# Cross attention: where ScalarE copies the next head's mixed weights

## What was changed

In units with preparation for the next turn, ScalarE's `copy_mixed` moves from the end of unit 1 to its start, ahead of the wait for the unit's transposes, the copy of the transposed weights and the two exponentials. The copies of the queries in units 2 and 4 stay where they were.

```diff
             def turn(t, q, before, after):
                 for n in range(U):
+                    if after and n == PROJECT_AT[0]:
+                        copy_mixed(t + 1, 1 - q, BANKS[0])
                     act.wait_ge(turned, t * U + n + 1)
                     act.activation(pT[:, n % 2, :, :].rearrange("p j s -> p (j s)"), ps[:, 2 + n % 2, :], ACT.Copy)\
                         .then_inc(pT_ready, 1)
...
                         exps(t, n + 2)
                     elif after:
                         exps(t + 1, n + 2 - U)
-                    if after and n in PROJECT_AT:
+                    if after and n in PROJECT_AT[1:]:
                         j = PROJECT_AT.index(n)
-                        if j == 0:
-                            copy_mixed(t + 1, 1 - q, BANKS[0])
-                        else:
-                            copy_q(t + 1, 1 - q, j - 1, BANKS[j])
+                        copy_q(t + 1, 1 - q, j - 1, BANKS[j])
```

## The program it belongs to

```python
x = _layernorm(x + _L1_xattn_ref(x, ctx_1024, mask_BxS2_bf1, L1_xattn_Wq, L1_xattn_Wk, L1_xattn_Wv, L1_xattn_Wo), axis=-1)
...
q = (text_hidden @ Wq).reshape(B, T_text, N_HEADS, HEAD_DIM).transpose(0, 2, 1, 3)
k = (vision_tokens @ Wk).reshape(B, T_vis, N_KV_HEADS, HEAD_DIM).transpose(0, 2, 1, 3)
v = (vision_tokens @ Wv).reshape(B, T_vis, N_KV_HEADS, HEAD_DIM).transpose(0, 2, 1, 3)
k = jnp.repeat(k, GROUPS, axis=1)
v = jnp.repeat(v, GROUPS, axis=1)
scores = jnp.einsum('bhtd,bhsd->bhts', q, k) / scale
...
attn = jax.nn.softmax(scores, axis=-1)
...
out = jnp.einsum('bhts,bhsd->bhtd', attn, v)
out = out.transpose(0, 2, 1, 3).reshape(B, T_text, N_HEADS * HEAD_DIM)
return out @ Wo
```

## Baseline

| | |
|---|---|
| median of three runs | 1885.48 us |
| profiled execution | 1893.28 us, span 1891.5 us |
| TensorE matmuls busy | 1738.3 us (92%) |
| VectorE busy | 1246.6 us (66%) |
| ScalarE busy | 1008.1 us (53%) |
| granted TensorE clock, mean | 0.973 |

### Profiler output for the unedited kernel

How to read it: one execution, slowest core, us unless ns; L and a number is a source line. 1 busy time by engine, 2 the same in 40 slices (tenths; PEclk the granted TensorE clock), 3 DMA queues, 4 the chain that set the end, 5 groups by cost and what they waited for, 6 DMA issues and landing times. The chain is left out here.

```text
span 1891.5 us, 29233 instructions
## 1 busy us (share of the span) xinstructions
PE 1738.3 (92%) x9804; PEld 1215.0 (64%) x9804; DVE 1246.6 (66%) x3267; ACT 1008.1 (53%) x2326; POOL 129.7 (7%) x121
## 2 busy tenths in 40 slices
PE   6799999999999999999999756999999899999897
PEld 3577667667776776776677644555554567767654
DVE  5788888888888888888888666222224554544535
ACT  5677777677777777777777344111112344444411
POOL 1001001100101110011101000000000000000000
PEclk8999999999999999999999787999999999999999
DMA  2101110110111011111101101133231100000010
GB/s 92 34 13 30 40 28 19 35 40 16 29 37 41 10 32 41 17 29 36 40 14 18 21 34 40 50 97 88 86 97 42 42 28 15 14 28 0 20 42 31
DMA packets 136436, 69.25 MB, mean 37 GB/s; under 512 B 110064, under 2 KB 118768, under 8 KB 136048
## 3 DMA queue, kind: packets, MB, share of 16 engines
q1 hardware_dynamic: 136304, 67.51, 13.9%
HBM read 60.06 MB, written 7.41 MB: 36 GB/s over the span
## 5 line engine op out<-in xcount | busy, mean ns | idle before, releaser
L448 PE MATMUL ps<-xT,w_in 128*128 128x512 f32 x512 | 232.7, 603 | 12.4 <-DMA w_in<-in_w_in 7.3
L1592 PE MATMUL ps<-xT,m_w 128*128 128x512 f32 x400 | 182.6, 600 | 1.1 <-ACT xT L157 1.1
L448 PEld LDWEIGHTS ps<-xT,w_in 128*128 128x128 f32 x512 | 95.5, 193 | 117.9 <-issue 110.5
L999 DVE SCALAR_TENSOR_TENSOR conv<-raw,conv_cur,conv 128x1020 f32<-128x1020 f32 (+2 forms) x96 | 122.4, 1276 | 43.5 <-ACT conv L757 41.2
L1629 ACT ACTIVATE m_sg<-ps 128x512 f32<-128x512 f32 x50 | 29.9, 597 | 222.2 <-PE ps L1592 222.2
L1672 DVE TENSOR_TENSOR m_mid<-ps,m_weight 128x512 f32<-128x512 f32 x44 | 30.4, 692 | 165.4 <-PE ps L1592 165.4
L1592 PEld LDWEIGHTS ps<-xT,m_w 128*128 128x128 f32 x400 | 76.9, 193 | 77.2 <-issue 74.8
L476 PE MATMUL ps<-w_z,xT 128*128 128x256 f32 x512 | 123.6, 379 | 0.0
L999 DVE SCALAR_TENSOR_TENSOR vT<-raw,conv_cur,vT 128x1020 f32<-128x1020 f32 (+2 forms) x96 | 122.1, 1272 | 1.7
L636 PE MATMUL ps<-w_out,E 128*128 128x256 f32 x512 | 116.4, 381 | 0.0
L1037 DVE SCALAR_TENSOR_TENSOR Bm<-ps,c_neg,E 128x128 f32<-128x128 f32 x256 | 77.6, 345 | 51.7 <-PE ps L523 45.1
(11 more groups left out here) (296 smaller groups left out, 3739.2 us busy)
## 6 DMA issues: line engine op xcount, KB each, us to landing
m_w<-in_m_w SPq DMA_DIRECT2D x25, 384.0 KB, 3.4
w_in<-in_w_in SPq DMA_DIRECT2D x16, 512.0 KB, 4.0
m_weight<-m_comb_rows SPq DMA_DIRECT2D x20, 256.0 KB, 4.5
x_w<-in_x_w SPq DMA_DIRECT2D x8, 640.0 KB, 3.8
w_z<-in_w_in SPq DMA_DIRECT2D x16, 256.0 KB, 3.1
w_out<-in_w_out SPq DMA_DIRECT2D x16, 256.0 KB, 3.0
d_blocks_out<-blk_uu SPq DMA_DIRECT2D x16, 256.0 KB, 2.0
f_raw<-in_f_w SPq DMA_DIRECT2D x8, 384.0 KB, 3.0
```

What stands on the lines that cost most here:

```text
L448: done = pe.matmul(ps[:, 2 * (ct % 2) + h, :], w_in[:, c, ct * P:(ct + 1) * P], k.xT[:, c, h * 512:(h + 1) * 512], start=c == 0, stop=c == ...
L999: ins = dve.scalar_tensor_tensor(to, src, conv_cur[:, w:w + 1], to, ALU.mult, ALU.add)
L1592: done = pe.matmul(ps[:, 4 + 2 * half + m, :], w_gu[q][:, m, c, :], k.xT[:, c, half * HALF:(half + 1) * HALF], start=c == 0, stop=c == KT - 1)
```

## Expected

The prediction took TensorE to bound the cross attention, with ScalarE counting only where TensorE waits. It took 1.07 - 0.11 = 0.96 us a turn, 6.7 us over seven turns, from 1885.5 us: 1878.8 us, range 1876.8 to 1881.8 us.

## On the chip

Change in run time: -0.38%.

The kernel after the change takes 1878.48 us, the median of 18 runs (1875.85 to 1882.86), against 1885.48 us before, also of 18 runs (1882.77 to 1890.81). The ratio is 0.9962, with a 95% interval of 0.9954 to 0.9970. That is a gain of 7.0 us between the medians, and of 7.2 us by the ratio (5.7 to 8.7 us by its interval). The forecast was 1878.8 us.

A forecast was written before the change was run, and what follows sets the result against it.

The forecast's parts named there:

- The price of the wait: Unit 2's first query projection (L1927), waiting for ScalarE's copies: 5.63 against the second projection's 4.56 us, so 1.07 us a turn.
- The slip of the transposed weights: ScalarE's copy of the transposed weights, and the value products waiting for it, start at most 0.11 us later a turn.
- The forecast's 6.7 us: Total gain at unit 2's first projection: 1.07 - 0.11 = 0.96 us a turn, over seven of the eight turns.
- The way in which it could have failed: Both copies land before the transposed weights; TensorE waits 1.18 instead of 1.07 us: 0.8 us slower, 1886.3 us; slower: chance 0.02.

## Afterwards

### Why the prediction came true

**The main cause.** TensorE waited once in each of seven turns, at the first query projection, for ScalarE's copies of the mixed weights (the products `a` of the query and key weights and `out_w` of the value and output weights), which stood behind the copy of a unit's transposed softmax weights and two exponentials. Moved ahead, they are done long before they are wanted, and the wait is gone: 1878.48 us against 1885.48 us, ratio 0.9962 (0.9954 to 0.9970), and 243.9 us against 236.7 us from the first to the last projection in the traces. Two experiments tie it to the wait and not to what else the order of ScalarE does. With the change in place and two useless copies put back where the old ones stood, the kernel took 1877.82 us, ratio 0.9964 (0.9950 to 0.9978), so a busy ScalarE at that place costs nothing that these runs show. With TensorE's program untouched and only the copy of `a` moved, the wait fell from 0.81 to 0.33 us and the time by 3.2 us, ratio 0.9983 (0.9973 to 0.9993), about half.

**The price of the wait was read from a twin, not from the idle row.** The row of the projection shows 0.81 us of idle time, which over seven turns would be 5.7 us. The forecast instead set the first projection against the second, which does the same work behind the same value products (the matmuls that read the transposed weights, L1966) and waits for nothing: from the start of the value products to the end of the projection 5.63 against 4.56 us, 1.07 us a turn. After the change the first one takes 4.57 us, so 1.06 us were in fact freed. The 0.25 us beyond the idle row are two things that the rows show. Without a wait, the projection's first matmul starts at 1545.78 us, 0.16 us ahead of the modelled end of the value products (1544.81 + 1.13 us), with its weight load ahead of it at 1545.57 us; with the wait, load and matmul both started at 1557.34 us:

```profile
1557.34 0.30 PEld L1927 LDWEIGHTS ps<-xT,x_a 128*128 128x128 f32 x2 [1.22 <-ACT x_out_w L2020]
```

And the group of eight matmuls behind a wait lasts 3.70 us in place of 3.60 us. The Trainium skill, on the page "TensorE: Matmul & The Clock Gate", section "Part 2: What happens when you issue a matmul", says that TensorE pulls weight loads ahead of matmuls in flight. The trace agrees: the load starts 0.21 us ahead of its matmul where nothing holds it, and with it where a wait does.

**The slip of the transposed weights was put too high.** The moved copies now stand ahead of the copy of the transposed weights. The forecast let the second copy run its full 0.59 us from the end of the matmul that it waits for, and took 0.11 us a turn as the most that the transposed weights, and then the value products, could lose. Against the start of that matmul's group (L1923), the copy of the transposed weights began at 1554.75 - 1553.25 = 1.50 us before and at 1544.17 - 1542.62 = 1.55 us after, so it slipped by 0.05 us; the value products began at 2.16 us before and 2.19 us after, a slip of 0.03 us. The missing piece is that the next copy starts 0.49 us behind the one ahead of it (1543.68 and 1544.17 us), though that lasts 0.60 us. The Trainium skill, on the page "ScalarE: Activation LUTs", section "What ACT_TABLE_LOAD costs", says that activations back to back overlap by about 93 ns; the trace has about 0.11 us here. With the measured 0.03 us the sum is 1.06 - 0.03 = 1.03 us a turn, 7.2 us in seven, the 7.2 us by which the traces differ from the first to the last projection. The forecast's 6.7 us were 0.5 us short of that, which the whole times (a gain of 5.7 to 8.7 us) could not tell apart.

**The way in which it could have failed is real, but was not entered.** The forecast named it: copies that land in front of the transposed weights make TensorE wait there. With one more copy at that place, put there on top of the change, TensorE idled 0.39 us at the value products and the kernel took 1881.49 us, ratio 0.9980 (0.9971 to 0.9989), half of the gain given back. The change avoids this since both copies overlap with work that TensorE does first: the first, at 1542.82 us, runs during the matmuls that make the mixed output weights (L1923, from 1542.62 us), the second, at 1543.68 us, during the transposes of the unit's softmax weights (L1956, from 1543.48 us).

**What stays open.** With ScalarE as before and only TensorE's wait split in two, the trace shows the same half of the gain (240.4 us from the first to the last projection), but the median fell only from 1885.47 to 1884.82 us, ratio 0.9996 (0.9986 to 1.0006), an interval that ends short of the expected 3.4 us. At like granted clock these runs were 1.3 us (0.972 or less) and 2.7 us (0.975 or more) faster than the kernel before, and six of their eleven fell into the lower group, where it was six of 22 before. That accounts for part of what is missing. Whether the split wait itself brought the lower clock or costs something elsewhere in the program stays open.

### What to carry to other kernels

When the engine that bounds a stage waits for a side engine, look in the side engine's queue for what stands ahead of the awaited item, and move that item to the first idle time after its input is ready; here two copies of 0.6 us went into an idle time of 3.3 us, of which ScalarE still spends 2.0 us waiting for their input. Price the wait by a twin group that does the same work without waiting, since the idle row alone (0.81 us) missed a quarter of what the wait cost (1.06 us). Then see what the moved item now stands in front of: one copy more there cost half of the gain.

### What was not expected

The position of the first projection in the traces reached from 1491.9 to 1502.3 us over the eight kernels profiled here, whose programs compute the same ahead of it, while from the last projection to the end all eight took 145.3 or 145.4 us. One profile of each kernel would have put the gain at 16.8 us; the stretch that the change can reach put it at 7.2 us.

Copies from a constant in SBUF into a spare tile, which some experiments added, were no cheaper than those from PSUM: 0.62 us for one of 128 x 512, with the next copy 0.53 us behind it, against 0.60 and 0.49 us.
